# Value products moved ahead of the first row products, warming products between rows, and VectorE's low-bit looks moved in a fused attention and feed-forward kernel

## What was changed

Two more V pieces (V2, V3) come ahead of the first row products; V4 to V7 follow whole, each behind four rows; the twelve rows left come after V7, each with two warming products ahead of it, written to a bank that nobody reads then. VectorE makes its own ten looks without waiting for ScalarE's, and the reductions that join both come behind the copy of the first transposed heads.

```diff
-V_FIRST = 2
-ROWS_AHEAD = (3, 3, 3, 3, 3, 1, 2, 2, 2, 2, 2, 2)
+V_FIRST = 4
+ROWS_AHEAD = (4, 4, 4, 4)
+FILL = 2
...
-            dve.wait_ge(looked_at, 2 * LOOKS)
-            nc.vector.reduce_max(low_max[:, 0:1], low_sum[:, :], AX_X).then_inc(checked, 1)
             for k in range(LOOKS, len(chunks)):
                 chunk_landed(dve, k)
                 nc.vector.reduce_max(low_max[:, 1 + k - LOOKS:2 + k - LOOKS], low_half(k), AX_X).then_inc(checked, 1)
-            dve.wait_ge(checked, 1 + len(chunks) - LOOKS)
-            nc.vector.reduce_max(worst_low[:, :], low_max[:, :], AX_X).then_inc(worst_made, 1)
...
             nc.vector.tensor_copy(headsT[:, 0, :].rearrange("p (j q) -> p j q", j=QT), heads_t[:, :, :]).then_inc(headsT_made, 1)
+            dve.wait_ge(looked_at, 2 * LOOKS)
+            nc.vector.reduce_max(low_max[:, 0:1], low_sum[:, :], AX_X).then_inc(checked, 1)
+            dve.wait_ge(checked, 1 + len(chunks) - LOOKS)
+            nc.vector.reduce_max(worst_low[:, :], low_max[:, :], AX_X).then_inc(worst_made, 1)
+            normalise(1, HT, SUMS[-1][0][0])
             dve.wait_ge(worst_landed, DMA)
             nc.vector.tensor_reduce(flag[:, :], worst_row[:, :], AX_X, ALU.max).then_inc(flag_set, 1)
-            normalise(1, HT, SUMS[-1][0][0])
             normalise(2, SUMS[-1][0][0], H)
...
                 if kind == "V" and k >= V_FIRST:
-                    for half in range(2):
-                        for _ in range(ROWS_AHEAD[2 * (k - V_FIRST) + half]):
-                            row_product(next(rows))
-                        values(k, (half,))
+                    for _ in range(ROWS_AHEAD[k - V_FIRST]):
+                        row_product(next(rows))
+                    values(k)
                     continue
...
             for n in rows:
+                keep_warm(FILL, ring[3])
                 row_product(n)
```

## The computation

```python
# x: (2, 2048, 256); 16 heads of 16 features; float32
q, k, v = split_heads(x @ Wq), split_heads(x @ Wk), split_heads(x @ Wv)
qc = q - q.mean(axis=-1, keepdims=True)
kc = k - k.mean(axis=-1, keepdims=True)
cov = einsum('bhsd,bhtd->bhst', qc, kc) / D
q_var, k_var = var(q, ddof=1), var(k, ddof=1)
scores = cov + q_var[..., :, None] * k_var[..., None, :] / D
out = softmax(scores) @ v                    # per head, then merged
x = layernorm(x + out @ Wo)
h = silu(lin(x, w1)) * lin(x, w2)            # 256 -> 1024
h = gelu(lin(h, h1)); h = gelu(lin(h, h2))   # 1024 -> 1024, exact gelu
x = layernorm(x + lin(h, w3))                # lin: x @ w.T * s
```

## The kernel as it stood

| | us |
|---|---|
| time, median of 3 (378.52 to 378.71) | 378.62 |
| profiled execution | 380.61 |
| its span, slowest core (7) | 378.7 |
| span of its shortest core (5) | 356.4 |
| granted clock, mean over the span, core 7 / core 5 | 0.909 / 0.960 |
| TensorE busy, core 7 | 339.4 (90%) |
| VectorE busy, core 7 | 239.8 (63%) |
| ScalarE busy, core 7 | 219.4 (58%) |

### One profiled run, no edit

The page is one execution under the profiler, slowest core; times in us unless marked ns, Lnnn a source line. Parts: engine busy times, 40 slices in busy tenths (PEclk is TensorE's granted clock), DMA queues, the critical chain, the costliest instruction groups (busy, mean ns, idle before and its releaser), DMA issues.

```text
span 378.7 us, 5224 instructions; the slowest of 8 cores (356.4 to 378.7 us)
## 1 busy us (share of the span) xinstructions
PE 339.4 (90%) x1895; PEld 163.7 (43%) x1895; DVE 239.8 (63%) x430; ACT 219.4 (58%) x438; POOL 61.0 (16%) x101
## 2 busy tenths in 40 slices
PE   6996999999979899899999899940997999999994
PEld 3342444423213223232323233510455888888884
DVE  5875555398979989899999789049016651212135
ACT  1685011144768798798989689850666662333443
POOL 9959601211211211121120000000000000000000
PEclk9999555558999999999999899995899999999999
DMA  7455995467888487766859200000000000000001
GB/s 210 165 181 118 226 216 148 122 200 215 233 198 233 127 204 211 198 169 201 230 136 209 55 0 2 0 2 0 1 2 3 0 2 0 2 0 0 0 3 55
DMA packets 23236, 40.49 MB, mean 107 GB/s; under 512 B 8606, under 2 KB 14600, under 8 KB 23208
## 3 DMA queue, kind: packets, MB, share of 16 engines
q0 software_dynamic: 7488, 23.70, 22.3%
q1 hardware_dynamic: 15720, 16.42, 18.1%
HBM read 23.83 MB, written 4.70 MB: 75 GB/s over the span
## 4 chain that ended last, share of the span: by engine, by line
PE 60%; DVE 13%; DMA 9%; SPq 9%; ACT 5%; issue 2%; ACTq 0%
PE ps_row L1005 19%; PE ps_sum L891 10%; PE ps_row L839 8%; PE ps_col L821 6%; PE ps_col L868 6%; DVE part_max L664 4%; DMA Q<-max_part 3%; DVE low_max L701 3%; ACT probs L559 3%; PE ps_row L868 3%; PE ps_col L879 2%; DMA Q<-q_vars 2%; PE ps_row L908 2%; SPq L402 2%; SPq L366 2%
## 5 line engine op out<-in xcount | busy, mean ns | idle before, releaser
L664 DVE TENSOR_REDUCE part_max<-ps_row 128x1 f32<-128x512 f32 x256 | 160.5, 684 | 35.4 <-PE ps_row L839 33.7
L559 ACT ACTIVATE probs<-ps_col 128x512 f32<-128x512 f32 x202 | 106.6, 605 | 54.2 <-PE ps_col L868 34.8
L839 PE MATMUL ps_row<-K,Q 51*128 51x512 bf16 x256 | 93.5, 435 | 6.6 <-DMA K<-k_vars 3.0
L868 PE MATMUL ps_col<-Q,K 51*128 51x512 bf16 x324 | 78.4, 397 | 5.0 <-DMA Q<-max_part 4.3
L891 PE MATMUL ps_sum<-probs,V 128*17 128x512 f32 x512 | 69.4, 615 | 0.7 <-ACT probs L559 0.7
L1005 PE MATMUL ps_row<-hid,weights 128*128 128x512 f32 x256 | 58.8, 391 | 0.0
L868 PEld LDWEIGHTS ps_col<-Q,K 51*128 51x128 bf16 x324 | 26.7, 97 | 72.5 <-ACT probs L559 41.5
L1005 PEld LDWEIGHTS ps_row<-hid,weights 128*128 128x128 f32 x256 | 48.1, 188 | 10.5
L754 DVE TENSOR_TENSOR hid<-raw,hid 128x512 fp32r<-128x512 f32 x24 | 16.5, 689 | 47.4 <-ACT hid L618 47.3
L868 PE MATMUL ps_row<-Q,K 51*128 51x512 bf16 x108 | 43.3, 401 | 1.3 <-ACT probs L559 1.3
L839 PEld LDWEIGHTS ps_row<-K,Q 51*128 51x128 bf16 x256 | 22.7, 112 | 27.7 <-issue 12.5
(11 more groups left out here) (102 smaller groups left out, 298.4 us busy)
## 6 DMA issues: line engine op xcount, KB each, us to landing
weights<-w_stage POOLq DMA_DIRECT2D x22, 512.0 KB, 6.2
w_stage<-in_ffn_h POOLq DMA_DIRECT2D x16, 512.0 KB, 4.9
k_rows<-stage SPq DMA_DIRECT2D x8, 384.0 KB, 5.0
K<-k_rows SPq DMA_DIRECT2D x16, 192.0 KB
w_stage<-in_ffn_w POOLq DMA_DIRECT2D x6, 512.0 KB, 5.7
x_in<-in_x_keys SPq DMA_DIRECT2D x4, 512.0 KB, 7.9
K<-k_rows SPq DMA_DIRECT2D x16, 128.0 KB
K<-k_rows SPq DMA_DIRECT2D x16, 64.0 KB
```

What stands on the lines that cost most here:

```text
L559: nc.scalar.activation(probs[g % 2][:, e, :], col_bank[COL_BANK[4 * g + e]][:, :], ACT.Exp).then_inc(exp_done, 1)
L664: nc.vector.reduce_max(part_max[:, p, side, tile, c:c + 1], ps_row[:, n % RRING * BANK:(n % RRING + 1) * BANK], AX_X).then_inc(row_free, 1)
L839: nc.tensor.matmul(ps_row[:, n % RRING * BANK:(n % RRING + 1) * BANK], Q[p % SLOTS][side][rows, tile:NQ:QT], K[p % SLOTS][side][rows, c * ...
L868: nc.tensor.matmul(col_bank[COL_BANK[k]][:, :], K[p % SLOTS][side][rows, tt * P:(tt + 1) * P], Q[p % SLOTS][side][rows, :], start=(half == ...
```

## Measured

The kernel now needs 6.5% less time.

The changed kernel takes 356.99 us in the median of four runs (352.89 to 365.74), the kernel before beside it 378.66 us (378.52 to 379.4). The ratio is 0.9348, with a 95% interval of 0.9283 to 0.9413, taken over the executions in which no die ran disturbed (352.89 and 354.96 us for the changed kernel); the other two, 359.01 and 365.74 us, had two neighbouring cores each at a mean clock of 0.90 to 0.91.

What follows compares the result with a forecast made beforehand. Bounds: VectorE's wait and looks at attention's end, low-clock TensorE in the first rows. 378.6 less 13 and 1 is 364.6; about 342 if all ran as core 5; some 15 of 22 us won back gives 349 us, range 340 to 363.

Steps and rivals of the forecast that it cites:

- The two mechanisms it named: End of attention: VectorE's idle time before its looks; first row products: TensorE's wait for K's rows, then low clock.
- a step on VectorE's room for its looks: End of attention: 11.3 us of looks fit in 14.2 us idle, ending before the turned sums are there.
- The main cause: End of attention: VectorE's looks made in idle time; about 13 us of stall go, perhaps 1 us more behind it.
- The low clock behind the wait for K's rows: First row products: two V pieces, about 4 us, fill the 3.0 us wait; clock mostly holds on most cores.
- The mis-sized term: First row stretch: some 15 us of the 22 us between longest and shortest core won back.
- A yardstick of one core's best case: Whole kernel: if every core runs as core 5 did, 356.4 - 14, about 342 us.
- the 342 us of the sum: Whole kernel: core 5's 356.4 us less 14, if every core ran as core 5 did.
- the two yardstick cores: Kernel before: cores 7 and 5, ending at 378.7 and 356.4 us, 22.3 us apart, nearly all from the first row stretch.
- The warming products between the last twelve rows: Last twelve first rows: warming products should hold the clock where VectorE's 0.68 us a row is the bound.
- The way to the other side: First rows: V pieces ahead delay first maxima, low clock lasts over 50 us again on slowest core: 381 us; slower 0.03.

## Review

### Why the prediction was right

It foresaw 349 us in a range of 340 to 363; measured were 357.0 us in the median of 352.9 to 365.7. The two mechanisms it named are the ones the runs show; a step on VectorE's room for its looks and the size of one term missed.

- **The main cause: VectorE no longer waits for ScalarE's looks before its own.** Forecast: about 13 us of TensorE's 13.9 us wait and 1 us of slow work behind it. Measured: the wait is gone whole, and from ScalarE's last look to the projection the chain went from 30.1 to 14.3 us, 15.8 us less, of the 27.7 us between the longest spans before and after. With this edit alone the kernel took 358.1 us against 373.3 beside it, 15.2 us less in the median, and 365.4 against 376.1, 10.7 us less, in another set. With all but this edit it took 368.3 us and TensorE still waited 13.9 us.
- **A step that missed, at no cost.** The prediction had VectorE's ten looks end before the turned sums are there, reading the 14.2 us of idle time as the room for them. That idle time ran to ScalarE's last look; the turned sums were there 3.5 us earlier, about 10.7 us into it. After the change the 11.35 us of looks end 0.6 us behind the turned sums, and the quotients start only then. TensorE does not wait all the same, because its first transpose comes 0.5 us after the quotients end. By these rows one more chunk to look at, about 1.1 us, would have brought a wait back; that is an estimate.
- **The low clock behind the wait for K's rows.** The prediction took it that two V pieces in the 3.0 us wait would mostly hold the clock. All eight cores show 0.99 or 1.00 from 36 to 52 us in each of four profiles with the V pieces ahead (the change twice, once without its looks part and once without its warming products). With thirty warming products in the wait instead, and V where it was, no core fell there either (354.3 us against 358.1 without them, executions that overlap). A longer wait of 8 to 12 us, with V's order unchanged, put all eight cores at 0.50 and the time at 374.3 us. So it is the idle time that counts, not V's order, though in waits of 1.2 to 3.0 us some cores fell and some did not.
- **The mis-sized term: how much of the 22 us between the longest and shortest core comes back.** The prediction put in about 15. The profiled executions show 11.9 us for all that lies ahead of the last look, and the medians leave 21.7 - 15.8 = 5.9; later the row part (V pieces ahead, warming products) gave 5.2 us beside the moved looks and 5.0 us by itself, by medians. Against the three shortest of seven executions of the kernel before (360.8 to 365.3 us) it gave nothing by itself, while the looks moved alone, in their shortest execution, gained 12.7 us. A fall that lasts to 76 us costs its core 14 to 19 us (356 to 360 us against 341 in one execution), but it comes to some cores in some executions, so its removal moves the median by less.
- **What took the rest.** A yardstick of one core's best case was used for the slowest of eight. After the change the cores end at 341.5 to 351.0 us: the best is the 342 us of the sum, and the slowest ends 9.5 us behind it. TensorE of the slowest waits 5.3 us in all for row maxima, 3.6 of them at 93 us, where the best core waits 0.6, and its clock reads 0.69 in 92 to 100 us. The prediction had no term for this wait. It is not new: before the change the two yardstick cores waited 4.3 and 3.5 us for maxima. How the rest of the 9.5 us comes about is argued, not shown, since no run took the wait away.
- **The warming products between the last twelve rows.** They hold the clock to 60 us, as was forecast, but it is worth nothing that shows: without them the kernel took 351.7 us (349.9 to 352.4), in another set of runs than the whole change, and VectorE with its 0.68 us a row, busy 7.5 and 7.9 of 8 us, is the bound there. With them the clock falls soon after the first column products come, within 60 to 76 us on all eight cores.
- **The way to the other side** (381 us, late maxima and a lower clock for longer) did not come: the first column product started at 59.3 us on the longest core, against 74.7 before. Against a core that had kept its clock before (56.0 us) it is 3.3 us later.

What stays open: why of cores with the same 1.6 us of wait one falls and one doesn't, where the clock of 0.81 comes from that some cores read ahead of the rows, and what sets two neighbouring cores at a mean clock near 0.90 in some executions of the changed kernel.

### What to carry to other kernels

When an engine stands between two pieces of its own work because one join waits for another engine, move the join behind the next thing that others wait for, and let the work run in the idle time: that was worth 15.8 us in the chain here. When cores with the same program differ by tens of us, compare their granted clocks stretch by stretch and look at what TensorE did just ahead of the fall; a wait of about 2 us ahead of a long busy stretch cost some cores 14 to 19 us and others nothing. Moving work is judged by where its inputs are ready, not by how long the engine had stood idle: the looks fitted by half a microsecond. Don't put one core's best case in the sum for the slowest of eight.

### What the runs showed of the hardware

- In these traces a short wait went either way and a long one did not. With TensorE waiting 1.2 to 3.0 us for K's rows, five of eight cores fell to 0.50 in the kernel before and, at 1.6 to 2.6 us, five of eight with VectorE's looks alone moved (cores with 1.6 us did both); where four cores waited 0.3 to 1.6 us, one fell, at 1.3; with 7.9 to 12.1 us all eight fell; with no wait, none of the cores stayed low at 44 to 52 us in any profile.
- With the looks alone moved, core 4 fell to 0.50 (1.2 GHz) and stayed there while its TensorE was recorded busy 8.00 of 8 us in each window from 36 to 68 us, with 17 to 18 matmul records in place of 31. The Trainium skill, "TensorE: Matmul & The Clock Gate", section "What's actually happening", says that the throttled state is the default and that activity releases it. The kernel with K's rows loaded late agrees with its first half: behind 7.9 to 12.1 us of idle time all eight cores read 0.50. The second is not borne out by busy time as recorded: on core 4 it did not bring the clock back in 32 us, while cores 1 and 5 of the same execution, recorded as just as busy, read 1.00 and 0.97 in 52 to 60 us. The measurement decides.
- The same kernel before ran within 0.3% in one set of runs (378.5 to 379.4 us) and from 361 to 385 us over two others. An even time is no sign that no core falls: in the profile of the even set five of eight had.
